# Layer norm of an attention and FFN block: units of 256 tokens normalised in pairs

### What is the reference?

```python
# x: (4, 1024, 256); hidden 256, 16 heads of 16, FFN width 2048 (4-bit weights with scales)
def _layernorm(x, axis=-1, eps=1e-05):
    m = jnp.mean(x, axis=axis, keepdims=True)
    v = jnp.var(x, axis=axis, keepdims=True)
    return (x - m) / jnp.sqrt(v + eps)

xn = _layernorm(x)
attn = softmax(causal(q @ k.T / 4)) @ v          # q, k, v = split(xn @ w_attn + b_attn), per head
ffn  = (gelu(xn @ Wg.T) * (xn @ Wu.T)) @ Wd.T    # Wg, Wu, Wd dequantised
x + attn @ w_proj + b_proj + ffn
```

### What was edited?

Units 0 and 1, and units 2 and 3, of batches 1 to 3 share one chain of root steps, on four columns (two per unit) instead of two. `mv` gets four columns; the root and its work columns stand in `stats`, which is free once the moments are made, so `rs` is gone. The steps of a unit were in consecutive entries, two units 22 entries apart; now a pair's root steps stand in every second entry, the two transposes of a pair 8 entries apart, and loads and refills are moved. VectorE waits before the moments for its own last step and, by a count of applications, for the units that used `stats` before. Batch 0 keeps its order of one unit after the other.

```diff
         if b + 1 < B:
             if g == 1:
-                for u in range(NU):
-                    at(1 + 11 * u).append(("ln_load", b + 1, u))
-                    for n, step in enumerate(norm_steps(b + 1, u)):
-                        entries[2 * (4 + 11 * u) + n].append(step)
-                    at(12 + 11 * u).append(("ln_turn", b + 1, u))
-                for u in range(3):
-                    at(22 + 11 * u).append(("refill", b + 1, u))
+                for u, moments in ((0, (8, 10)), (2, (49, 56))):
+                    first = 46 * (u // 2)
+                    entries[max(2, first - 6)].append(("ln_load", b + 1, u))
+                    entries[max(2, first + 2)].append(("ln_load", b + 1, u + 1))
+                    for n in range(2):
+                        entries[moments[n]].append(("ln_moments", b + 1, u + n))
+                        entries[first + 35 + n].append(("ln_apply", b + 1, u + n))
+                        entries[first + 38 + 8 * n].append(("ln_turn", b + 1, u + n))
+                    for r in range(ROOT_STEPS):
+                        entries[first + 12 + 2 * r].append(("ln_root", b + 1, u, r))
+                entries[50].append(("refill", b + 1, 0))
+                entries[58].append(("refill", b + 1, 1))
+                entries[95].append(("refill", b + 1, 2))
...
-        stats = sb("stats", [P, 2, 6], f32)
-        mv = sb("mv", [P, 2, 2], f32)
-        rs = sb("rs", [P, 2, 2], f32)
+        stats = sb("stats", [P, 12], f32)
+        mv = sb("mv", [P, 4, 2], f32)
...
+        def moments_column(b, u):
+            return 2 * (u % 2) if b else 0
...
                 elif s[0] == "ln_moments":
                     b, u = s[1:]
                     tile = tokens_of(b, u)
+                    wait(dve, dve_step, linked[0])
+                    wait(dve, ln_ready, 2 * (b * NU + u - (u % 2 if b else 0)))
                     dve.wait_ge(ln_loaded[u], (b + 1) * 16)
                     for t in range(2):
-                        last = nc.vector.bn_stats(stats[:, t, :], tile[:, t, :])
+                        last = nc.vector.bn_stats(stats[:, 6 * t:6 * t + 6], tile[:, t, :])
                     link(last)
                     dve.wait_ge(dve_step, linked[0])
                     for t in range(2):
-                        last = nc.vector.bn_aggr(mv[:, t, :], stats[:, t, :])
+                        last = nc.vector.bn_aggr(mv[:, moments_column(b, u) + t, :], stats[:, 6 * t:6 * t + 6])
                     link(last)
                 elif s[0] == "ln_root":
                     r = s[3]
-                    var, root, work = mv[:, :, 1], rs[:, 0, :], rs[:, 1, :]
+                    width = 4 if s[1] else 2
+                    var, root, work = mv[:, 0:width, 1], stats[:, 0:width], stats[:, 4:4 + width]
...
-                    for t in range(2):
-                        nc.vector.tensor_scalar(tile[:, t, :], tile[:, t, :], mv[:, t, 0:1], rs[:, 0, t:t + 1],
+                    for c in range(moments_column(b, u), moments_column(b, u) + 2):
+                        t = c % 2
+                        nc.vector.tensor_scalar(tile[:, t, :], tile[:, t, :], mv[:, c, 0:1], stats[:, c:c + 1],
                                                 ALU.subtract, ALU.mult).then_inc(ln_ready, 1)
```

### Where does the old version spend its time?

One profiled execution on the slowest core, in us unless ns is written; L12 is line 12 of the kernel. 1 busy time (PEld: TensorE's weight loads), 2 busy tenths in 40 slices (PEclk: granted clock), 3 DMA queues, 4 the chain that ended last, 5 costly groups with the idle time before them and its releaser, 6 DMA issues.

```text
span 1279.5 us, 22862 instructions
## 1 busy us (share of the span) xinstructions
PE 1163.7 (91%) x8372; PEld 859.1 (67%) x8372; DVE 875.0 (68%) x2289; ACT 746.1 (58%) x1519; POOL 503.3 (39%) x469
## 2 busy tenths in 40 slices
PE   3569689989899999989999999989999999999997
PEld 3569576756676776766777776766766666666666
DVE  7985578588674757578675757578686667576623
ACT  4434346645565655556676655656666555566673
POOL 2454434432434344533535343542534243434343
PEclk9779799989999999999999999999999999999999
DMA  6102402312412023322422023322322033302001
GB/s 138 46 25 83 123 2 68 99 43 83 133 59 84 9 71 122 95 71 91 117 76 84 9 62 124 90 82 92 117 74 84 9 102 114 101 9 60 27 25 50
DMA packets 76463, 94.48 MB, mean 74 GB/s; under 512 B 12992, under 2 KB 63552, under 8 KB 76352
## 3 DMA queue, kind: packets, MB, share of 16 engines
q1 hardware_dynamic: 65616, 86.53, 22.7%
q10 hardware_dynamic: 10736, 6.49, 1.8%
HBM read 48.57 MB, written 44.04 MB: 72 GB/s over the span
## 4 chain that ended last, share of the span: by engine, by line
PE 60%; DVE 20%; DMA 9%; POOL 3%; issue 3%; ACT 2%; SPq 1%; POOLq 0%; ACTq 0%; DVEq 0%
PE bank L850 18%; PE bank L1000 9%; PE bank L913 9%; PE bank L961 9%; PE bank L946 7%; DVE MX L762 4%; DVE bank L764 3%; PE bank L895 3%; DMA QS<-qk_parts 3%; DMA QF<-in_L_attn_encodings 3%; PE bank L936 2%; DVE A L815 2%; DMA PR<-in_L_ffn_up_scales 1%; DVE A L809 1%; PE bank L905 1%
## 5 line engine op out<-in xcount | busy, mean ns | idle before, releaser
L611 ACT ACTIVATE PR<-bank 128x512 f32<-128x512 f32 (+3 forms) x768 | 368.8, 493 | 354.0 <-PE bank L946 351.8
L764 DVE CUSTOM_DVE_ANT_0 bank<-bank,causal 128x128 f32<-128x128 f32 (+3 forms) x512 | 249.4, 494 | 97.1 <-PE bank L913 94.3
L554 POOL TENSOR_TENSOR A<-A,U 128x512 f32<-128x512 f32 x128 | 165.6, 1294 | 370.5 <-DVE A L815 370.5
L913 PE MATMUL bank<-KS,QS 96*128 96x512 bf16 (+3 forms) x768 | 239.4, 337 | 47.4 <-DMA QS<-qk_parts 22.5
L1000 PE MATMUL bank<-WD,HI 128*128 128x256 f32 x1024 | 257.7, 318 | 25.0 <-POOL LO L559 19.7
L946 PE MATMUL bank<-QS,KS 99*128 99x512 bf16 (+3 forms) x768 | 254.2, 338 | 4.4 <-DMA QS<-MT 3.0
L850 PE MATMUL bank<-xT,WU 128*128 128x256 f32 x1536 | 251.0, 302 | 6.1 <-DVE WU L674 5.6
L850 PE MATMUL bank<-xT,WG 128*128 128x256 f32 x1536 | 252.6, 304 | 0.2 <-DVE WG L674 0.2
L850 PEld LDWEIGHTS bank<-xT,WG 128*128 128x128 f32 x1536 | 212.5, 194 | 22.7 <-issue 13.3
L850 PEld LDWEIGHTS bank<-xT,WU 128*128 128x128 f32 x1536 | 209.8, 193 | 26.5 <-issue 14.7
L762 DVE TENSOR_REDUCE MX<-bank 128x1 f32<-128x512 f32 x256 | 175.8, 687 | 65.0 <-PE bank L913 63.0
(11 more groups left out here) (87 smaller groups left out, 1167.1 us busy)
## 6 DMA issues: line engine op xcount, KB each, us to landing
qk_parts<-PX SPq DMA_DIRECT2D x32, 384.0 KB, 2.6
KS<-qk_parts SPq DMA_DIRECT2D x32, 384.0 KB, 6.2
QS<-qk_parts SPq DMA_DIRECT2D x32, 384.0 KB, 6.9
qk_parts<-PX SPq DMA_DIRECT2D x32, 256.0 KB, 3.0
head_outputs<-OD SPq DMA_DIRECT2D x32, 256.0 KB, 2.0
xn_parts<-PX SPq DMA_DIRECT2D x12, 512.0 KB, 2.9
xT<-xn_parts ACTq DMA_DIRECT2D x12, 512.0 KB, 3.8
res<-in_L_attn_encodings SPq DMA_DIRECT2D x20, 256.0 KB, 3.2
```

The lines of the kernel that those rows point to most:

```text
L554: nc.gpsimd.tensor_tensor(A[:, i % 2, :], A[:, i % 2, :], U[:], ALU.mult).then_inc(product, 1)
L611: nc.scalar.activation(PR[:, t % 2, h, 0:512 - off], wbank[use % 2][:, 0:512 - off], ACT.Exp, scale=0.25).then_inc(w_free, 1)
L764: nc.vector.tensor_tensor_reduce(out=bank[:, 0:w], in0=bank[:, 0:w], in1=causal[:, 512 - w:], scale=1.0, scalar=LOWEST, op0=ALU.add, op1=A ...
L913: last = nc.tensor.matmul(dst[:, 0:k1 - k0], QS[0:KS_ROWS, g % 2, h, qb * P:(qb + 1) * P], KS[0:KS_ROWS, g % 2, h, k0:k1], start=True, sto ...
```

### How long did it take before?

| | |
|---|---|
| time, median of 3 runs (lowest, highest) | 1278.27 us (1276.7, 1282.0) |
| profiled execution: its time / its span | 1281.22 us / 1279.5 us |
| TensorE matmul busy | 1163.7 us (91%) |
| VectorE (DVE) busy | 875.0 us (68%) |
| ScalarE (ACT) busy | 746.1 us (58%) |
| GpSimd (POOL) busy | 503.3 us (39%) |
| chain that ended last, by engine | PE 60%, DVE 20%, DMA 9% |
| of it, loads into QF | 3% |
| mean granted TensorE clock | 0.971 |

### What happened to the run time?

The edit cost 0.74% of the run time.

| | before | changed |
|---|---|---|
| median of 6 runs (lowest, highest) | 1277.99 us (1276.7, 1282.0) | 1287.82 us (1285.12, 1290.48) |
| ratio, 95% interval | 1 | 1.0074 [1.0054, 1.0094] |
| profiled execution's span | 1279.5 us | 1288.1 us |
| TensorE busy | 1163.7 us | 1163.6 us |
| VectorE busy | 875.0 us | 867.2 us |

The change made the kernel slower by about 9.5 us. TensorE did the same work in the same time, so its idle time grew by the whole difference of the spans: 1279.5 - 1163.7 = 115.8 us before, 1288.1 - 1163.6 = 124.5 us after.

The account below looks back on a forecast made before the run. It took VectorE and TensorE as both close to full where the next batch is normalised. Stretch gains of 5, 1 and 3 us make 9 us; 1278.3 - 9 gives 1269 us, between 1260 and 1280.

Parts of the forecast that it names:

- the sum: Over the second head groups of batches 0 to 2, 9 us of about 23 us spared on VectorE reach the end.
- the three normalising stretches: Second head group of batches 0 to 2, VectorE and TensorE both close to full; gains of 5, 1 and 3 us.
- The strongest way to the other side: Second transpose of a pair waits for the first's store, TensorE stops about 2 us twice per stretch; about 1290 us, slower 0.09.
- VectorE's saving: Six of sixteen root chains go, 72 small VectorE instructions; 17 us by their means, 14 us at the cheapest mean.
- The 23 us of the forecast: VectorE time spared in the normalising stretches, about 23 us, of which 9 us reach the end and the rest becomes idle.
- A mean of 444 ns: Mean time, 0.444 us, of one of three iterating root instructions, used to price a chain's nine at 2.9 us.
- Waits for loads: VectorE's statistics wait 9.3 us for their loads; this should at least halve, loads standing six to nine entries ahead.

### Why was the prediction wrong?

The prediction said 1269 us; 1287.82 us were measured, 0.74% slower than before instead of 0.7% faster.

- **The main cause of the loss is the end of the normalising group**, the head group in which the next batch is normalised. The change moved a batch's third transpose from entry 68 to 84, its fourth from 90 to 92 and the third refill from 88 to 95. SyncE issues its transfers in the order of the list, and there it also issues the max rows (the maxima of the next group's scores, entry 83) and, last, the staging (the loads of q and k for the scores that follow). The staging now stood behind two stores of normalised units instead of one, and the second came late, since its unit's split waits until the first store has landed. The staging went out 2.5, 1.7 and 1.1 us later against the next group's start, TensorE waited 2.0 to 2.7 us for it in each batch (0.8 us in one batch before), and the four exponentials behind the group took 27.7 instead of 20.3 us in sum. With both transposes moved up ahead of the max rows, and the refill left where the change had it, the kernel took 1279.78 us, a ratio to before of 1.0003 [0.9978, 1.0028]; with the third moved up and the fourth left it took 1284.70 us.
- **The step that failed** is the sum. It let 9 us of what VectorE is spared reach the end (5, 1 and 3 us in the three normalising stretches) and took the new places of transposes and refills as free. It had not asked who shares the queue of the store that each transpose triggers. The places were not free: putting the transposes, the refill and the applications of a pair elsewhere took 1.24% off the changed kernel. And of the 9 us the three normalising groups gave 2.3: the first came out 4.0 us shorter, the others 0.4 and 1.3 us longer.
- **The end of the group is not the whole account.** With the new places of transposes and refills alone, and a chain for each unit as before, the kernel took 1280.75 us, 1.0020 [0.9995, 1.0044], although the four exponentials behind the groups took 29.1 us: the groups themselves were 6.7 us shorter than in the changed kernel. So in the places of the change the shared chain, with the order of steps that came with it, cost time instead of winning it. Of the 6.7 us, 4.5 us lie around the first pair's applications, but with these spread out alone the changed kernel still took 1287.10 us. Which of the steps it is stays open.
- **The strongest way to the other side** came closest: it saw that the second split of a pair must wait for the store of the first, and put the slow outcome at 1290 us. The wait was there, 3.5 us on ScalarE and 5.0 us on VectorE in batch 0. But it was sought in both pairs of each stretch, with TensorE stopped by an occupied bank. TensorE stopped so, for more than 0.3 us at a time, in batch 0 alone, for 1.4 and 1.6 us; what cost in all three batches was the pair at the group's end, through the late staging. That 1290 us lies so near 1287.82 us is in part luck.
- **The third refill beside the staging** takes part: moved into the next group alone, it brought 1281.24 us, 6.6 us less than the changed kernel. In ratios to the kernel before that is 1.0074 to 1.0025. No overlap with the gain of the earlier transposes (1.0074 to 1.0003) shows: with both, and the applications of a pair 5 entries apart (1.0070 alone), the ratio is 0.9950, which is what the three single gains add up to.
- **A gain can be had, in other places.** With transposes earlier, refill later and the applications of a pair 5 entries apart, the changed kernel took 1272.87 us, 0.5% faster than before. How much of that the places give and how much the shared chain is not separated: with two chains side by side in exactly these places it took 15.8 us more, but the kernel before had none side by side. What the shorter chains are worth against the kernel before's order of one unit after the other was not measured.
- **VectorE's saving was mis-sized.** By the means the iterating root lines were to give 17 us, 14 us at the cheapest mean; they fell by 13.0 us, the applications took 3.2 us more, and VectorE's busy time fell by 7.8 us in all. (The 23 us of the forecast are a little more than its terms, 17 us and half of 9.3 us, give.) A mean of 444 ns was mostly waiting, as the last section shows, and this doesn't go away with the instruction.
- **Waits for loads** were to halve at least; they fell from 9.3 to 5.4 us, by four tenths.

### What carries over to other kernels?

When steps are moved in a static order, list for each step what it triggers on an engine's DMA queue, and what stands behind it there: here a store put a few entries ahead of the loads for the next group delayed these by 1.1 to 2.5 us and took back more than the saved engine time had won. Spread the tail of a pair (stores, refills) over places where the next group's loads are not being issued; here the shorter chain came out ahead of the kernel before only once its end was moved too. A small instruction's mean time is no price: look at median and longest, and at what held the long ones.

### What did the runs show of the hardware?

The small root instructions take 0.16 us by the median, with two columns and with four alike. Those over 0.6 us, 36 before and 35 after among roots and applications (35.2 and 35.6 us in sum), all lay over an operation of GpSimd and ended 0.01 to 0.15 us after its end; of the shorter ones, none ran inside one. So 72 instructions fewer left the number of long ones as it was. One such place in the changed kernel, VectorE first, then GpSimd:

```profile
311.03 3.42 DVE L732 TENSOR_SCALAR QF<-QF,mv,stats 128x256 f32<-128x256 f32 x4
```

```profile
311.01 1.28 POOL L564 TENSOR_TENSOR A<-A,U 128x512 f32<-128x512 f32 x1 [0.62 <-DVE A L829]
313.03 1.28 POOL L569 TENSOR_TENSOR LO<-A,HI 128x512 fp32r<-128x512 f32 x1 [0.74 <-ACT HI L643]
```

Four applications, 0.41 us each by the median, took 3.42 us. The Trainium skill's page "SBUF — State Buffer", section "Who interferes with whom", says that these two engines contend for a shared pair of ports, and that it is an exclusive lock. The ends of the long instructions agree.
